# A routed transformer layer on eight cores: two mask store buffers, shorter angle and gate arithmetic, a mask-free first rotation

**Profiler page.** The page is one execution under the profiler, slowest core; times in us unless marked ns, Lnnn a source line. Parts: engine busy times, 40 slices in busy tenths (PEclk is TensorE's granted clock), DMA queues, the critical chain, the costliest instruction groups (busy, mean ns, idle before and its releaser), DMA issues.

```text
span 1468.6 us, 39735 instructions; the slowest of 8 cores (1452.0 to 1468.6 us)
## 1 busy us (share of the span) xinstructions
PE 1262.1 (86%) x14115; PEld 711.5 (48%) x14115; DVE 862.2 (59%) x1856; ACT 1197.5 (82%) x1313; POOL 149.2 (10%) x179
## 2 busy tenths in 40 slices
PE   0698887897688588998889989999998999968997
PEld 0354354543356344554446645555554555534553
DVE  1878478666745377755784477448545565273334
ACT  0788787886677598998899989999998999977881
POOL 2101000013223300000001001001001000111000
PEclk9999999898899799999999999999999999977999
DMA  9634531018457633226136526255345341234667
GB/s 189 189 116 124 73 65 37 27 45 165 134 158 160 145 55 62 53 41 98 37 95 104 100 52 85 55 90 71 66 73 79 65 62 20 63 130 155 195 191 237
DMA packets 145356, 145.37 MB, mean 99 GB/s; under 512 B 74253, under 2 KB 116237, under 8 KB 144752
## 3 DMA queue, kind: packets, MB, share of 16 engines
q0 software_dynamic: 77920, 51.01, 23.8%
q1 hardware_dynamic: 65040, 88.75, 20.3%
q10 hardware_dynamic: 2208, 3.06, 0.8%
HBM read 136.77 MB, written 46.79 MB: 125 GB/s over the span
## 4 chain that ended last, share of the span: by engine, by line
PE 55%; DVE 19%; issue 10%; ACT 7%; DMA 5%; SPq 1%; DVEq 1%; ACTq 1%; another core or an unknown queue 0%; POOL 0%; POOLq 0%
PE PS L796 15%; PE PA L811 6%; PE PB L811 6%; ACT pt L1605 5%; PE PG L704 5%; PE PG L689 4%; PE PG L490 3%; PE PG L454 3%; PE PG L433 3%; DVE r_q L837 2%; DMA mt_scr<-FA 2%; PE PS L750 2%; PE PG L598 2%; DMA FA<-rw 2%; PE PG L443 1%
## 5 line engine op out<-in xcount | busy, mean ns | idle before, releaser
L1605 ACT ACTIVATE pt<-PS 128x1024 bf16<-128x1024 f32 x1024 | 1013.2, 1027 | 168.6 <-PE PS L796 123.9
L796 PE MATMUL PS<-qt,kt 64*128 64x512 bf16 x2048 | 414.4, 399 | 52.5 <-ACT pt L1605 47.1
L811 PEld LDWEIGHTS PA<-vt,pt 128*128 128x128 bf16 x4096 | 244.1, 100 | 218.6 <-issue 90.5
L811 PE MATMUL PA<-vt,pt 128*128 128x65 bf16 x4096 | 300.5, 197 | 18.1 <-DVE oq L906 18.1
L811 PE MATMUL PB<-vt,pt 128*128 128x65 bf16 x4096 | 298.3, 196 | 3.1 <-issue 2.5
L811 PEld LDWEIGHTS PB<-vt,pt 128*128 128x128 bf16 x4096 | 199.8, 99 | 4.6 <-issue 2.6
L796 PEld LDWEIGHTS PS<-qt,kt 64*128 64x128 bf16 x2048 | 102.9, 93 | 125.4 <-issue 75.8
L837 DVE CAST r_q<-PG 128x512 bf16<-128x512 f32 x112 | 77.3, 690 | 115.0 <-PE PG L433 48.4
L433 PE MATMUL PG<-ckv,wk 128*128 128x512 bf16 x256 | 80.0, 398 | 9.0 <-DVE r_q L837 7.3
L454 PE MATMUL PG<-wv,ckv 128*128 128x128 bf16 x1024 | 80.9, 224 | 0.4 <-issue 0.3
L704 PE MATMUL PG<-FA 128*128 128x512 bf16 x256 | 78.6, 388 | 2.8 <-DVE FA L1267 2.8
(11 more groups left out here) (240 smaller groups left out, 1454.6 us busy)
## 6 DMA issues: line engine op xcount, KB each, us to landing
FA<-x SPq DMA_DIRECT2D x32, 512.0 KB, 3.7
bb<-x SPq DMA_DIRECT2D x32, 256.0 KB
sg_scr<-bb SPq DMA_DIRECT2D x32, 256.0 KB
a_scr<-bb SPq DMA_DIRECT2D x32, 256.0 KB
mt_scr<-FA SPq DMA_DIRECT2D x32, 256.0 KB
FA<-fw POOLq DMA_DIRECT2D x32, 256.0 KB, 4.7
FA<-fw POOLq DMA_DIRECT2D x8, 1024.0 KB, 8.9
FA<-sg_scr SPq DMA_DIRECT2D x16, 512.0 KB, 4.5
```

The costliest lines, as they stand in the source:

```text
L796: m = e.matmul(sb_[:, h * 512:(h + 1) * 512], kt[64 * h:64 * h + 64, p % 2, kc * 128:(kc + 1) * 128], qt[64 * h:64 * h + 64, p % 2, qb * 5 ...
L811: m = e.matmul((PA, PB)[h][:, c * 128:c * 128 + 65], pt[:, i % RING, h * 512 + c * 128:h * 512 + (c + 1) * 128], vt[:, p % 2, kc, h * VW:h ...
L1605: e.activation(pt[:, i % RING, :], s_bank(i), AF.Exp, scale=0.125).then_inc(sem["a_ex"], 1)
```

**Starting point.**

| what | value |
|---|---|
| median of three runs | 1472.58 us (1469.29 to 1473.32) |
| the profiled execution's own time | 1470.26 us |
| its span on the slowest core | 1468.6 us (cores 1452.0 to 1468.6) |
| TensorE matmul busy | 1262.1 us, 86% |
| ScalarE busy | 1197.5 us, 82% |
| VectorE busy | 862.2 us, 59% |
| GpSimd busy | 149.2 us, 10% |
| granted TensorE clock, mean of that core | 0.950 of full speed |
| exponentials of the main loop (L1605) | 1024 of 1027 ns, 1013.2 us |
| chain that ended last | PE 55%, DVE 19%, issue 10%, ACT 7%, DMA 5% |

**Task.**

```python
xn = layernorm(x)
# attention, all 4096 rows, 16 heads of 64
h = layernorm(xn) * ln_scale + ln_bias
c_q, c_kv = h @ w_down_q.T, h @ w_down_kv.T
q, k, v = c_q @ w_up_q.T, c_kv @ w_up_k.T, c_kv @ w_up_v.T
s = softmax(rope(q) @ rope(k).T / 8) @ v @ w_out.T + xn
# routed branch, on the 511 rows of largest weight
weights = xn @ router_w + router_b
sel = sorted(top 511 rows of weights)
xs, m = xn[sel], attention_mask[sel][:, sel]
q, k, v = rmsnorm(xs, ln1) @ wq, @ wk, @ wv          # q and k rotated by position_ids[sel]
x1 = xs + softmax(rope(q) @ rope(k).T / 8 + m) @ v @ wo
x2 = x1 + gelu(rmsnorm(x1, ln2) @ w1) @ w2
f = xn * (1 - selected) ; f[sel] = x2 * weights[sel]
y = x + s * silu(f)
```

**Modification.** The mask's turned block gets a second buffer, with a semaphore for each; the pace of the mask goes from 11 steps to 9 and the steps kept for it at the end from 28 to 20. Two of the value weight tiles move to make room and are loaded between the gathers of the second block. The angles of sine and cosine are made for both at once, with a rounding constant in place of casts and comparisons. The first rotation of the branch no longer waits for all mask stores. The squares for the second norm are taken as each row is done, its tile has two buffers, and the steps kept for the root go from 8 to 6. The gates are made with five operations for each block of rows, interleaved, in the same 18 steps. The cast of the output weights goes in eight pieces, between the loads of the first layer's weights.

```diff
+ROUNDING = 12582912.0
+ROOT_STEPS = 6
-MASK_FIRST, MASK_PACE = 6, 11
+MASK_FIRST, MASK_PACE = 6, 9
-MASK_STEPS = 28
+MASK_STEPS = 20
...
-    m1, m2 = ff(36, 2048), ff(44, 2048)
+    m1, m2 = ff(36, 2048), [ff(44, 2048), ff(52, 2048)]
-    fvw = [wsl[0], wsl[1], fb(52, 2048), fb(56, 2048)]
+    fvw = [wsl[0], wsl[1], fb(32, 2048), fb(28, 2048)]
+    hx = [fb(60, D), fb(62, D)]
...
-            e.tensor_scalar(th, th, invb, None, ALU.mult)
-            for tw, shift in ((tws[0], PI / 2.0), (tws[1], 0.0)):
-                e.tensor_scalar(tw, th, 1.0 / TWO_PI, 0.5 + shift / TWO_PI, ALU.mult, ALU.add)
-                e.tensor_copy(tz, tw)
-                e.tensor_copy(tw, tz)
-                e.scalar_tensor_tensor(tw, tw, -TWO_PI, th, ALU.mult, ALU.add)
-                e.tensor_scalar(tw, tw, shift, None, ALU.add)
-                e.tensor_scalar(tzf, tw, PI, TWO_PI, ALU.is_gt, ALU.mult)
-                e.tensor_tensor(tw, tw, tzf, ALU.subtract)
-                e.tensor_scalar(tzf, tw, -PI, TWO_PI, ALU.is_lt, ALU.mult)
-                e.tensor_tensor(tw, tw, tzf, ALU.add)
+            e.tensor_scalar(angle[:, 0:512], th, invb, PI / 2.0, ALU.mult, ALU.add)
+            e.tensor_scalar(angle[:, 512:1024], th, invb, None, ALU.mult)
+            e.tensor_scalar(turns, angle, 1.0 / TWO_PI, ROUNDING, ALU.mult, ALU.add)
+            e.tensor_scalar(turns, turns, ROUNDING, -TWO_PI, ALU.subtract, ALU.mult)
+            e.tensor_tensor(angle, angle, turns, ALU.add)
+            e.tensor_scalar(angle, angle, PI, -PI, ALU.min, ALU.max)
...
                 if fp + j == 0:
                     e.wait_ge(sem["v_tab"], 1)
-                    e.wait_ge(sem["dMT"], 16 * 32)
...
+                if qn == 3:
+                    e.scalar_tensor_tensor(hx[k % 2], x1[:, k, :], 1.0, x1[:, k, :], ALU.mult, ALU.mult, accum_out=rm[:, k, 0:1])
-            for k in range(4):
-                e.scalar_tensor_tensor(hn, x1[:, k, :], 1.0, x1[:, k, :], ALU.mult, ALU.mult, accum_out=rm[:, k, 0:1])
-            for _ in range(8):
+            for _ in range(ROOT_STEPS):
                 yield None
...
+            def gate_in(k):
+                e.tensor_scalar(zt, zx[k], stc[:, k, 1:2], stc[:, k, 4:5], ALU.subtract, ALU.mult)
+                e.scalar_tensor_tensor(x1[:, k, :], x1[:, k, :], stc[:, k, 0:1], zt, ALU.mult, ALU.add)
+            def gate_out(k):
+                e.scalar_tensor_tensor(x1[:, k, :], zs[k % 2], 1.0, x1[:, k, :], ALU.add, ALU.mult)
+                e.scalar_tensor_tensor(zt, zx[k], stc[:, k, 1:2], x1[:, k, :], ALU.subtract, ALU.mult)
+                e.scalar_tensor_tensor(zx[k], zt, stc[:, k, 2:3], zx[k], ALU.mult, ALU.add)
+            for part, k, n in ((gate_in, 0, 2), (gate_in, 1, 2), (gate_out, 0, 2), (gate_in, 2, 2), (gate_out, 1, 2),
+                               (gate_in, 3, 2), (gate_out, 2, 3), (gate_out, 3, 2)):
...
-            if n and a == 0:
-                e.wait_ge(sem["dMT"], 16 * 4 * n)
+            if n >= 2 and a == 0:
+                e.wait_ge(sem[f"dMT{n % 2}"], 64 * (n // 2))
...
+        e.wait_ge(sem["p_turn"], TURN[("fv", 3, 3)])
         for k in range(4):
-            e.wait_ge(sem["a_ex"], AT[("mt", 7)] + 6 + GATHER_PACE * k)
+            e.wait_ge(sem["a_ex"], AT[("mt", 7)] + 9 + GATHER_PACE * k)
             gather(mask[:, k, :], mt_scr, k, f"dMK{k}")
-        e.dma_start(out=wo_b, in_=wo_t)
...
+                if g == 1:
+                    r = slice((k - 8) * 128, (k - 7) * 128)
+                    e.dma_start(out=wo_b[r, :], in_=wo_t[r, :])
```

More of the change, by code:

```diff
@@ L356, in build_program @@
     hn = hns[0]
-    fvw = [wsl[0], wsl[1], fb(52, 2048), fb(56, 2048)]
-    th, tz, tws = ff(8, 512), fi(10, 512), [ff(12, 512), ff(14, 512)]
-    tzf = ff(10, 512)
+    fvw = [wsl[0], wsl[1], fb(32, 2048), fb(28, 2048)]
+    th, turns, angle = ff(8, 512), ff(8, 1024), ff(12, 1024)
     fq = [fb(36 + 2 * j, 512) for j in range(2)]
@@ L675, in ffn @@
                 for dc in range(DC):
-                    m = e.transpose(b.bitcast(BF16)[:, dc * 128:(dc + 1) * 128], hn[:, dc * 128:(dc + 1) * 128], idbf)
+                    m = e.transpose(b.bitcast(BF16)[:, dc * 128:(dc + 1) * 128], hx[c % 2][:, dc * 128:(dc + 1) * 128], idbf)
                 m.then_inc(*t.up(sem["p_turn"]))
@@ L1123, in ffn @@
             e.wait_ge(sem["dPB"], 16)
-            e.tensor_scalar(th, th, invb, None, ALU.mult).then_inc(*c.up(sem["v_own"]))
-            for tw, shift in ((tws[0], PI / 2.0), (tws[1], 0.0)):
[L1126 to L1147, removed]
+            e.tensor_scalar(angle[:, 0:512], th, invb, PI / 2.0, ALU.mult, ALU.add).then_inc(*c.up(sem["v_own"]))
+            e.tensor_scalar(angle[:, 512:1024], th, invb, None, ALU.mult).then_inc(*c.up(sem["v_own"]))
+            own()
+            e.tensor_scalar(turns, angle, 1.0 / TWO_PI, ROUNDING, ALU.mult, ALU.add).then_inc(*c.up(sem["v_own"]))
+            mask_step()
+            yield None
+            own()
+            e.tensor_scalar(turns, turns, ROUNDING, -TWO_PI, ALU.subtract, ALU.mult).then_inc(*c.up(sem["v_own"]))
+            own()
+            e.tensor_tensor(angle, angle, turns, ALU.add).then_inc(*c.up(sem["v_own"]))
+            mask_step()
+            yield None
+            own()
+            e.tensor_scalar(angle, angle, PI, -PI, ALU.min, ALU.max).then_inc(sem["v_sc"], 1)
+            for _ in range(4):
                 mask_step()
@@ L1240, in ffn, with second_norm @@
                 e.tensor_tensor(o, o, b[:, 0:256], ALU.add).then_inc(*t.up(sem["v_turn"]))
-                yield True
-            e.wait_ge(sem["v_turn"], t.k)
-            for k in range(4):
-                if k:
-                    own()
-                e.scalar_tensor_tensor(hn, x1[:, k, :], 1.0, x1[:, k, :], ALU.mult, ALU.mult, accum_out=rm[:, k, 0:1]).then_inc(*c.up(sem["v_own"]))
+                if qn == 3:
+                    if k:
+                        own()
+                    e.wait_ge(sem["v_turn"], t.k)
+                    e.scalar_tensor_tensor(hx[k % 2], x1[:, k, :], 1.0, x1[:, k, :], ALU.mult, ALU.mult, accum_out=rm[:, k, 0:1]).then_inc(*c.up(sem["v_own"]))
+                yield True
             own()
             e.tensor_scalar(rm[:, :, 1], rm[:, :, 0], 1.0 / D, 1e-6, ALU.mult, ALU.add).then_inc(sem["v_rm"], 1)
-            for _ in range(8):
+            for _ in range(ROOT_STEPS):
                 yield None
-            for k in range(4):
+            def second_norm(k):
                 if k == 0:
@@ L1254, in ffn @@
                     e.wait_ge(sem["dL2"], 16)
[L1255 to L1259, removed]
+                if k >= 2:
+                    e.wait_ge(sem["p_turn"], TURN[("x1t", k - 2)])
+                e.scalar_tensor_tensor(hx[k % 2], x1[:, k, :], rm[:, k, 2:3], ln2b, ALU.mult, ALU.mult).then_inc(sem["v_hn"], 1)
+            second_norm(0)
+            for k in range(4):
+                yield None
+                if k < 3:
+                    second_norm(k + 1)
+                yield None
                 b = turn()
@@ L1308, in ffn @@
             AT["w2"] = side.now
[L1309 to L1313, removed]
+            e.tensor_scalar(stc[:, :, 0], stc[:, :, 0], 0.5, None, ALU.mult).then_inc(*c.up(sem["v_own"]))
+            e.scalar_tensor_tensor(stc[:, :, 4], stc[:, :, 4], 0.5, stc[:, :, 2], ALU.mult, ALU.mult).then_inc(*c.up(sem["v_own"]))
+            own()
+            def gate_in(k):
                 e.wait_ge(sem[f"dZX{k}"], 16)
@@ L1316, in ffn @@
                     e.wait_ge(sem["v_pr"], k)
+                if k >= 2:
+                    e.wait_ge(sem["v_z"], k - 1)
+                e.tensor_scalar(zt, zx[k], stc[:, k, 1:2], stc[:, k, 4:5], ALU.subtract, ALU.mult).then_inc(*c.up(sem["v_own"]))
                 own()
-                e.tensor_scalar(zt, zx[k], stc[:, k, 1:2], stc[:, k, 2:3], ALU.subtract, ALU.mult).then_inc(*c.up(sem["v_own"]))
-                own()
-                e.scalar_tensor_tensor(x1[:, k, :], zt, stc[:, k, 4:5], x1[:, k, :], ALU.mult, ALU.add).then_inc(sem["v_pr"], 1)
@@ L1321, in ffn @@
[L1321 to L1328, removed]
-                own()
[L1330 to L1340, removed]
+                e.scalar_tensor_tensor(x1[:, k, :], x1[:, k, :], stc[:, k, 0:1], zt, ALU.mult, ALU.add).then_inc(sem["v_pr"], 1)
@@ new lines, in gate_out @@
+            def gate_out(k):
+                e.wait_ge(sem["a_zt"], k + 1)
+                e.wait_ge(sem["v_pr"], min(k + 2, 4))
+                if k:
+                    e.wait_ge(sem["v_z"], k)
+                e.scalar_tensor_tensor(x1[:, k, :], zs[k % 2], 1.0, x1[:, k, :], ALU.add, ALU.mult).then_inc(*c.up(sem["v_own"]))
+                own()
+                e.scalar_tensor_tensor(zt, zx[k], stc[:, k, 1:2], x1[:, k, :], ALU.subtract, ALU.mult).then_inc(*c.up(sem["v_own"]))
+                own()
+                e.scalar_tensor_tensor(zx[k], zt, stc[:, k, 2:3], zx[k], ALU.mult, ALU.add).then_inc(sem["v_z"], 1)
@@ L1342, in mask_quarter @@
```

(45 more changed lines are left out.)

**Forecast.** The prediction took VectorE's side work between TensorE and ScalarE as the bound in the mask's stretch and at the gates. It summed 18 + 7 + 3 = 28 us off 1472.6, forecasting 1444.5 us, range 1427 to 1463 us.

**Effect.** Run time went down by 2.4%.

The changed kernel took 1439.83 us (median of 4 runs) against 1472.95 us for the kernel before on the same chip. The ratio is 0.9758, with a 95% interval from 0.9725 to 0.9791. Some executions of every kernel come out longer, with the cores of one die at a lower clock, as one of the changed kernel did at 1463.23 us; the ratios and the medians given in the experiments leave them out (the changed kernel's is then 1439.42 us). The profiled execution took 1437.57 us.

A forecast was written before the change was run, and what follows sets the result against it.

The forecast's parts named there:

- VectorE bounds the mask's stretch: Feed-forward mask's stretch: neither TensorE nor ScalarE is full; VectorE's waits hold back rotations and turns that TensorE needs.
- 18 us net for the mask's stretch: Mask's stretch, angles included: 21 of 32 us lie on the path, less 3 us for late gathers.
- the 7.6 us counted for freeing the first rotation: First rotation of the branch: dropping its wait for the last mask store takes out VectorE's 7.6 us.
- the buffer's 19.1 us: Mask turns: a second store buffer takes out VectorE's 19.1 us of waiting for stores still reading its one buffer.
- the angles: 5 us forecast: Angles on VectorE: six operations for nineteen, most twice as wide, estimated at 5 us less.
- 3 us given back to gathers that land late: Mask's stretch: the shorter pace asks the same bytes in less time, costing 3 us through late gathers.
- 7 us at the gates: Gates: fewer scalings, halvings and passes save about 9 us of VectorE work, of which 7 us shows.
- 3 us at the norm: Second norm: squares taken behind each row and two fewer waiting steps give 3 us.
- The cast in eight pieces: Output weights' cast: splitting it in eight moves traffic only and gains nothing.
- The way to a slower kernel: Shorter pace makes gathers and stores collide, weight pieces delay first layer's weights: 1479 us; chance of slower 0.04.

**Why the prediction was right, and where a term of it was wrong.**

The main cause of the 33 us is the second store buffer of the mask, the largest of three parts; the gates with the second norm come next, then the angles. Through the mask's stretch (the mask of the routed branch is gathered, turned by VectorE and stored, block after block) VectorE no longer waits for the store of the block before. With that buffer taken back, at the old pace of 11 loop steps for a block, the kernel took 1452.81 us, and with the buffer 1437.45 us; the spans of the traces (median of the eight cores) put it at 12.6 us. At the new pace of 9 steps the kernel with one buffer took 1469.57 us, 30.5 us more by the spans. The old angles put back alone cost 8.2 us: 1442.47 against 1434.26 us on one chip, the latter with only the first rotation's wait put back, which cost nothing; by the spans 8.6 us. The old norm and gates put back together cost 12.4 us (1449.88 us, against the 1437.45 us of the old pace with two buffers on one chip) or 11.9 us by the spans.

By the spans 12.6 + 8.6 + 11.9 = 33.1 us, and the two traces differ by 32.9 us. That they agree so closely is in part luck. The buffer is measured against a kernel at the old pace, whose span is itself 5.1 us over that of the changed kernel; the other two are measured against the changed kernel, and against the one at the old pace the norm and gates are 6.8 us. The buffer was never added alone to the kernel before. Taken out of the changed kernel at the old pace it brings back 38.5 us of waits, where the kernel before had 19.1 us.

The stretches of the loop bear the three causes out without such sums. From exponential 160 to 256, the mask's stretch, the kernel before took 146.4 us and the changed one 127.2 us. At the old pace it is 140.7 us with one buffer and 125.2 us with two; with the old angles it is 134.2 us. From 912 to 928, the gates, it was 26.9 us before, 18.8 us in the changed kernel and 27.1 us with the old norm and gates.

The prediction was 1444.5 us, 28 us off; 1439.83 us were measured, inside its range of 1427 to 1463 us. Point by point:

- That VectorE bounds the mask's stretch, by holding back rotations and turns which TensorE needs: right. Before the change ScalarE waited 44.6 us for scores from 340 to 520 us, after it 31.3 us from 340 to 505 us, and 53.0 us from 340 to 510 us with one buffer at the new pace.
- 18 us net for the mask's stretch, angles included: right in its sum. Exponential 256 started 18.9 us earlier. That the sum came out is in part luck: terms inside it were off both ways.
- The term that failed is the 7.6 us counted for freeing the first rotation of the branch's queries of its wait on the mask stores, beside the buffer's 19.1 us. With the wait put back the changed kernel took 1434.26 us, no more than without it. The wait passed on a delay made earlier: five of the eight blocks had waited for their only buffer, and the last by 6.75 us. Taken out of the kernel before alone, it left the first scores waiting 5.23 us for the rows gathered back, and exponential 256 came 1.6 us earlier; the timed runs, 1469.13 us with a ratio from 0.992 to 0.9965, allow for more.
- The term that was too small is the angles: 5 us forecast, 8.2 us measured. The durations the forecast quoted do not give 5 us: nineteen operations of 693 ns against six would be 7 to 9 us less. Thirteen of the nineteen took only 424 to 444 ns, so VectorE's work fell by 5.5 us (9.8 to 4.3 us). The four exponentials from 168 to 172, just ahead of the sine, took 10.1 us with the old angles and 4.7 us in the changed kernel, which is that work. The rest stands ahead of it: exponentials 160 to 164 took 13.4 us for 9.9 us (9.6 to 11.6 us in the kernels with the new angles and two buffers). Rotations and mask turns stand between the angle operations in VectorE's order there; that this makes the rest is a reading and wasn't tested.
- 3 us given back to gathers that land late, for the shorter pace: VectorE did wait 5.4 us for gathers, but at 11 steps it waited too, 4.1 us in one kernel with two buffers and 8.0 us in another, so the shorter pace isn't shown to be the reason. In the timed runs the pace is neutral: 1437.45 us at 11 steps. With two buffers the pace could have stayed. With one buffer the shorter pace would have been a loss: 1469.57 us at 9 steps, 1452.81 us at 11.
- 7 us at the gates: right. From exponential 912 to 928 the changed kernel won 8.1 us, and 8.3 us were lost when the old gates were put back. VectorE's work fell by 8.5 us (32.1 to 23.6 us), where about 9 were forecast. The prediction had the gates' time as VectorE's work; the trace adds how it reaches ScalarE: its tangents waited 1.61 and 3.62 us, and the exponentials stood behind them.
- 3 us at the norm: near in size, 2.3 us between exponentials 480 and 592 with the old norm put back. The change won 5.2 us in that stretch, and 3.4 us of it came back with the old pace alone. The prediction had no such gain of the pace, and why it falls there wasn't looked into.
- The cast in eight pieces was put at nothing. It wasn't tried alone; the loop's stretch from exponential 544 to 916 moved by 2.7 us in all.
- The way to a slower kernel, gathers and stores colliding, did not come. The DMA engines went from 0.69 to 0.79 busy, and VectorE's longest wait for a gather was 3.1 us.
- 28 us off 1472.6 us is 1444.6 us, not 1444.5; nothing hangs on it.

The granted clock bears the reading out: 0.86 of full speed over the mask's stretch before, 0.92 after, and 0.83 with one buffer at the new pace, means of stretches that mix the levels of 1.2 and 2.4 GHz. In the part with the angles and the second block's wait, 380 to 420 us, it was 0.75 before and 0.89 after. TensorE's timeline around the first rotation of the kernel before (498 to 516 us; start, length, the idle time before it) shows what this does:

```profile
500.09 0.39 PE L796 MATMUL PS<-qt,kt 64*128 64x512 bf16 x2
511.55 0.58 PE L610 MATMUL PG<-FA 64*128 64x512 bf16 x1 [11.07 <-DVE FA L854]
...
512.62 0.61 PE L796 MATMUL PS<-qt,kt 64*128 64x512 bf16 x2
```

The same two score matmuls take 0.39 us ahead of the 11.07 us without work and 0.61 us behind it, where the mean clock of 500 to 520 us was 0.66. So a stall costs its own length and some slower matmuls with it.

The mask's blocks repeat the same idle time, store after store. The Trainium skill, page "Perfetto Trace Analysis", section "Optimization Strategy", reads a gap that repeats on the engine that should be saturated as a possible sign of too few buffers for the next tile. The trace agrees in the cause, though the gaps stand on VectorE, which was 59% busy before: 38.5 us of them at seven of eight blocks with one buffer, and no turn of a block that waited over 1 us for a store with two.

The angles' gain has a second part beside their number. The trace shows an f32 operation of one tensor with constants over 1024 columns at 694 ns, and one of two tensors at 1227 ns. The Trainium skill, page "VectorE: DVE Perf Modes", section "The perf-mode tier table", says the same of the two kinds: the first runs at twice the rate in f32, the second at the plain rate. The new form has three of the cheap kind and one of the dear kind at full width.

**What to carry to other kernels.**

When one engine turns tiles that another queue stores, look at its waits for its own stores before anything that stands later: the wait at the end of the chain can be only the place where earlier ones come out, and freeing it alone can move the wait to the next reader, as it did here. Try a pace only after the buffer is there: two steps less for a block cost 13 to 17 us with one buffer (1457.5 against 1444.7 us by the spans, 1469.57 against 1452.81 us timed on two chips) and nothing in the timed runs with two. And where a helper engine's chain feeds an operation that stands in the order of the busiest engine, count the whole queue behind it and not only the chain's durations.

**What the runs showed that was not expected.**

- How little of a longer wait on VectorE is hidden. With one buffer it waited 38.5 us for stores at a pace of 11 steps, and the median core's span was 12.6 us over that with two buffers. At a pace of 9 it waited 55.7 us, 17.2 us more, and the span was 30.5 us over that with two buffers, 17.9 us more (12.8 us more than the span with one buffer at 11 steps, 1444.7 to 1457.5 us). Two thirds of the first waits are hidden, and of the further ones a quarter at most; that the scores two steps ahead are then used up is the reading I give it, and it wasn't tested.
- At the pace of 11 steps and with two buffers, a rotation that waited 10.2 us for the last store left the median core's span as it was (1431.6 against 1432.1 us), with ScalarE idle for 6.75 us there. Without the wait it was idle at the same place in several shorter pieces, the longest of 3.53 us.
- How unevenly one buffer delays its blocks: VectorE's waits for the store of the block before ran from 1.24 to 14.15 us at the same pace of 11 steps, the longest at the second block (11.20 us) and the last.
